# Adaptive graph layers on one Trainium2 core: 16 batches of layer 3 projected during neighbour selection, masks and statistics reordered, low parts shared with GpSimd

**Profiler page.** How to read it: one execution, slowest core, us unless ns; L and a number is a source line. 1 busy time by engine, 2 the same in 40 slices (tenths; PEclk the granted TensorE clock), 3 DMA queues, 4 the chain that set the end, 5 groups by cost and what they waited for, 6 DMA issues and landing times. The chain is left out here.

```text
span 1469.2 us, 30223 instructions
## 1 busy us (share of the span) xinstructions
PE 1314.1 (89%) x8890; PEld 730.2 (50%) x8920; DVE 1104.4 (75%) x2202; ACT 820.0 (56%) x1364; POOL 562.5 (38%) x864
## 2 busy tenths in 40 slices
PE   6689978999999499999999999999829963999997
PEld 2255554555555255555555555555405642555554
DVE  0498787888888558887888888887759877676665
ACT  4634345777777434555544555555443432677776
POOL 0100126777778401222222222222320010688887
PEclk9899978999999799999999999999959995999999
DMA  9756100000000111111122111111014520122222
GB/s 326 254 173 216 66 8 1 2 0 0 0 0 0 29 29 30 30 30 30 29 39 40 35 29 29 29 29 30 1 49 155 188 69 1 37 85 79 79 81 98
DMA packets 106078, 89.36 MB, mean 61 GB/s; under 512 B 70828, under 2 KB 70956, under 8 KB 106024
## 3 DMA queue, kind: packets, MB, share of 16 engines
q1 hardware_dynamic: 105832, 88.62, 20.2%
q0 software_dynamic: 192, 0.07, 0.0%
HBM read 54.86 MB, written 17.04 MB: 49 GB/s over the span
## 5 line engine op out<-in xcount | busy, mean ns | idle before, releaser
L538 PE MATMUL pair<-unit_lo,unit_hi 128*128 128x512 f16 x512 | 178.0, 385 | 25.5 <-ACT unit_hi L584 22.3
L584 ACT ACTIVATE unit_hi<-kept 128x512 f16<-128x512 f32 x128 | 79.6, 631 | 120.4 <-DVE kept L562 75.8
L1728 POOL TENSOR_TENSOR sq_lo<-sq,sq_hi 128x512 f16<-128x512 f32 x60 | 69.4, 1157 | 191.5 <-ACT sq_hi L1511 191.5
L542 PE MATMUL diag<-unit_hi 128*128 128x128 f16 x512 | 113.2, 221 | 0.0
L540 PE MATMUL pair<-unit_hi 128*128 128x384 f16 (+2 forms) x384 | 106.3, 277 | 0.0
L1260 POOL TENSOR_TENSOR x_all<-x_all,t 128x512 f32 (+1 forms) x64 | 81.2, 1269 | 50.8 <-ACT t L1164 41.2
L562 DVE TENSOR_TENSOR kept<-x_all,sim 128x512 f32<-128x512 f32 x128 | 81.2, 687 | 25.9 <-DMA sim<-rn_rows 25.2
L1292 PE MATMUL po<-an_h,xwh 128*128 128x512 f16 x256 | 98.0, 383 | 0.0
L1293 PE MATMUL po<-an_l,xwh 128*128 128x512 f16 x256 | 98.0, 383 | 0.0
L1294 PE MATMUL po<-an_h,xwl 128*128 128x512 f16 x256 | 97.8, 382 | 0.0
L1087 PE MATMUL po<-an_h,xwh 128*128 128x512 f16 x256 | 97.8, 382 | 0.0
(11 more groups left out here) (374 smaller groups left out, 4102.7 us busy)
## 6 DMA issues: line engine op xcount, KB each, us to landing
sim<-rn_rows SPq DMA_DIRECT2D x128, 256.0 KB, 3.6
x_all<-in_x_dram SPq DMA_DIRECT2D x16, 1024.0 KB, 14.2
out_dram<-x_all SPq DMA_DIRECT2D x64, 256.0 KB, 2.0
weights_a<-in_L_gnn_W_lang_dram SPq DMA_DIRECT2D x1, 1024.0 KB, 11.6
weights_b<-in_L_gnn_W_grav_dram SPq DMA_DIRECT2D x1, 1024.0 KB, 8.1
weights_a<-in_L_gnn_W_O_dram SPq DMA_DIRECT2D x1, 1024.0 KB, 10.3
an_h<-in_L_gnn_W_V_dram SPq DMA_DIRECT2D x1, 512.0 KB, 6.0
an_l<-in_L_gnn_W_V_dram SPq DMA_DIRECT2D x1, 512.0 KB, 7.8
```

What stands on the lines that cost most here:

```text
L538: nc.tensor.matmul(pair[i][:], stat, lo[:, r, :], start=first, stop=False, skip_group_check=True)
L542: last = nc.tensor.matmul(diag[:, i * P:(i + 1) * P], stat, stat, start=(first and i == 0), stop=final, skip_group_check=True)
```

**Timings so far.**

| | before |
|---|---|
| median of 3 runs | 1471.29 us (1470.66 to 1471.39) |
| the profiled execution's own time | 1471.27 us |
| span in its trace | 1469.2 us |
| PE busy | 1314.1 us, 89% |
| DVE busy | 1104.4 us, 75% |
| ACT busy | 820.0 us, 56% |
| POOL busy | 562.5 us, 38% |
| PE's mean granted clock | 0.951 |

**Computes.**

```python
x = layernorm(x + ada_gcn(x, adj, bias0))     # layer 0
x = layernorm(x + token_mix(x, adj, bias1))   # layer 1: adj * adj with the diagonal
x = layernorm(x + kernel_mix(x, W...))        # layer 2
x = layernorm(x + ada_gcn(x, adj, bias3))     # layer 3

def ada_gcn(xn, weight, bias):                # xn: nodes, batches, features
    x_norm = xn / max(norm(xn, over features), 1e-12)
    mean_sim = einsum('nbl,mbl->nm', x_norm, x_norm) / B
    A = mean_sim where m is among the 153 nearest of n without n itself, else 0
    deg = A.sum(axis=0);  dinv = rsqrt(deg) where deg > 0, else 0
    An = dinv[:, None] * A * dinv[None, :]
    return einsum('sd,sbl->dbl', An, einsum('nbl,lo->nbo', xn, weight)) + bias
```

**Patch.** Both layers. The weight parts, the column scale `SX` (a POOL power before, now an ACT square root and a DVE reciprocal) and in layer 0 the token weights move to the end of `similarity`, on DVE; SP loads `b1` there, behind the two weights, and waits for it:

```diff
+                if tokens:
+                    sp.dma_start(tokens.b1b[:], tokens.b1.partition_broadcast(P)).then_inc(b1_in, 16)
+                    sp.wait_ge(b1_in, 16)
...
+                ch = Chain(dve, weights_r)
+                dve.wait_ge(gmax_all, 1)
+                nc.vector.tensor_scalar(k.s(TMP_A), k.s(NSQ_MAX), 1e-30, None, ALU.max).then_inc(top_r, 1)
+                ch(nc.vector.tensor_scalar(ops.wa_h[:], k.adj[:], k.s(W_ADJ), None, ALU.mult))
+                ch(nc.vector.scalar_tensor_tensor(ops.wa_l[:], k.adj[:], k.s(W_ADJ), ops.wa_h[:], ALU.mult, ALU.subtract))
+                dve.wait_ge(top_root, 1)
+                ch(nc.vector.reciprocal(k.s(TMP_A), k.s(TMP_B)))
+                ch(nc.vector.tensor_scalar(k.s(SX), k.s(TMP_A), S_COL, None, ALU.mult))
+                if tokens:
+                    tokens.on_vector(k, ch)
+                if ahead:
+                    ahead.on_vector(k, ch)
...
+                act.wait_ge(top_r, 1)
+                nc.scalar.activation(k.s(TMP_B), k.s(TMP_A), ACT.Sqrt).then_inc(top_root, 1)
...
+    def on_vector(self, k, ch):
+        nc, w2 = k.nc, self.w2
+        ch(nc.vector.tensor_tensor(w2[:], k.adj[:], k.adj[:], ALU.mult))
+        ch(nc.vector.tensor_tensor(w2[:], w2[:], k.ident[:], ALU.add))
+        ch(nc.vector.tensor_scalar(k.s(TMP_A), k.s(M_ADJ), k.s(M_ADJ), S_W * S_W, ALU.mult, ALU.mult))
+        ch(nc.vector.tensor_scalar(k.s(TMP_B), k.s(TMP_A), 1.0, 1.0 / S_W, ALU.add, ALU.mult))
+        ch(nc.vector.reciprocal(k.s(W_SQ), k.s(TMP_B)))
+        ch(nc.vector.tensor_scalar(k.s(F_L1), k.s(W_SQ), k.s(W_SQ), LN_EPS * S_L1 * S_L1, ALU.mult, ALU.mult))
+        ch(nc.vector.tensor_scalar(self.w2h[:], w2[:], k.s(W_SQ), None, ALU.mult))
+        ch(nc.vector.scalar_tensor_tensor(self.w2l[:], w2[:], k.s(W_SQ), self.w2h[:], ALU.mult, ALU.subtract))
```

In `neighbours` the statistics use half of each row, the 256 columns on the side without the diagonal block, and stand right behind each block's sum; POOL writes the four `work` masks first and the four `sim` masks after; the POOL reduction of `worst` becomes a transposing matmul on PE and a DVE reduction of its one row:

```diff
+                def worst_to_row():
+                    pe.wait_ge(bad_in, 1)
+                    nc.tensor.matmul(dr[0:1, P:2 * P], worst[:], k.ident[:], start=True, stop=True,
+                                     skip_group_check=True).then_inc(bad_row, 1)
+
+                if ahead:
+                    ahead.project(pe, 0)
...
+                        if d == 0:
+                            worst_to_row()
+                    pe.wait_ge(bad_seen, 1)
...
-                    where = dict(compare_op=ALU.not_equal, base=i * P, pattern=[[-1, N]], channel_multiplier=1)
-                    pool.affine_select(out=sim[:, i, :], in_=sim[:, i, :], fill=0.0, **where).then_inc(masked, 1)
-                    pool.wait_ge(masked, 2 * i + 1)
-                    pool.affine_select(out=work[:, i, :], in_=sim[:, i, :], fill=SENT, **where).then_inc(masked, 1)
-                pool.wait_ge(top_r, 1)
-                pool.tensor_tensor(k.s(TMP_A), k.s(TMP_A), k.s(HALF), ALU.pow).then_inc(sx_r, 1)
-                pool.wait_ge(bad_in, 1)
-                pool.partition_all_reduce(worst[:], worst[:], P, RMAX).then_inc(bad_all, 1)
...
+                    pool.affine_select(out=work[:, i, :], in_=sim[:, i, :], fill=SENT, **off_diagonal(i)).then_inc(open_r, 1)
+                for i in range(C):
+                    pool.wait_ge(st, i + 1)
+                    pool.wait_ge(open_r, i + 1)
+                    pool.affine_select(out=sim[:, i, :], in_=sim[:, i, :], fill=0.0, **off_diagonal(i)).then_inc(masked, 1)
+                pool.tensor_scalar(k.s(TMP_A), k.s(SX), k.s(W_ADJ), S_EVAC, ALU.mult, ALU.mult).then_inc(scale_r, 1)
+                if tokens:
+                    tokens.on_pool(k, pool)
...
-                ch(nc.vector.tensor_scalar(wa_h[:], k.adj[:], k.s(W_ADJ), None, ALU.mult))
-                ch(nc.vector.scalar_tensor_tensor(wa_l[:], k.adj[:], k.s(W_ADJ), wa_h[:], ALU.mult, ALU.subtract))
-                nc.vector.tensor_scalar(k.s(TMP_A), k.s(NSQ_MAX), 1e-30, None, ALU.max).then_inc(top_r, 1)
-                for i in range(C):
-                    dve.wait_ge(masked, 2 * i + 1)
-                    nc.vector.bn_stats(bns[:, i, :], sim[:, i, :]).then_inc(st, 1)
+                    beside = slice(N // 2, N) if i < C // 2 else slice(0, N // 2)
+                    nc.vector.bn_stats(bns[:, i, :], sim[:, i, beside]).then_inc(st, 1)
...
-                dve.wait_ge(bad_all, 1)
-                ch(nc.vector.tensor_scalar(flag[:], worst[:], 4.5, None, ALU.is_gt))
+                dve.wait_ge(bad_row, 1)
+                nc.vector.tensor_reduce(top1[0:1, :], dr[0:1, P:2 * P], axis=AX_X, op=ALU.max).then_inc(bad_seen, 1)
+                dve.wait_ge(bad_seen, 1)
+                ch(nc.vector.tensor_scalar(flag[0:1, :], top1[0:1, :], 4.5, None, ALU.is_gt))
```

Layer 3 alone. `EarlyProjections` projects batches 0 to 15 inside `neighbours`: PE multiplies in fp32 with a weight scaled beforehand, ACT copies the bank to fp16 (high), PE subtracts that from the bank with a minus identity, ACT copies the rest (low):

```diff
+class EarlyProjections:
+
+
+
+    COUNT = 16
...
+    def begin(self, k, first, banks):
+        self.k = k
+        self.projected, self.hi_r, self.less_hi, self.lo_r = (k.sem(n) for n in (
+            "early_projected", "early_hi", "early_less_hi", "early_lo"))
+        self.banks = [first] + [banks[(b - 1) % C] for b in range(1, self.COUNT)]
+
+    def project(self, pe, b):
+        need(pe, self.lo_r, b - C + 1)
+        for c in range(C):
+            cs = slice(c * P, (c + 1) * P)
+            last = self.k.nc.tensor.matmul(self.banks[b][:, cs], self.k.X[:, b, cs], self.w[:], start=(c == 0), stop=False,
+                                           skip_group_check=True)
+        last.then_inc(self.projected, 1)
+
+    def subtract(self, pe, b):
+        pe.wait_ge(self.hi_r, b + 1)
+        self.k.nc.tensor.matmul(self.banks[b][:], self.minus[:], self.hi[:, b, :], start=False, stop=True,
+                                skip_group_check=True).then_inc(self.less_hi, 1)
+
+    def take_hi(self, act, b):
+        act.wait_ge(self.projected, b + 1)
+        self.k.nc.scalar.activation(self.hi[:, b, :], self.banks[b][:], ACT.Copy).then_inc(self.hi_r, 1)
+
+    def take_lo(self, act, b):
+        act.wait_ge(self.less_hi, b + 1)
+        self.k.nc.scalar.activation(self.lo[:, b, :], self.banks[b][:], ACT.Copy).then_inc(self.lo_r, 1)
```

On PE `project` of batch 0 stands ahead of the transposes, the rest behind them and ahead of the degrees; on ACT the copies stand around the square root and the counts:

```diff
+                if ahead:
+                    for b in range(1, ahead.COUNT + 1):
+                        if b < ahead.COUNT:
+                            ahead.project(pe, b)
+                        ahead.subtract(pe, b - 1)
+                        if b == 8:
+                            worst_to_row()
+                    pe.wait_ge(bad_seen, 1)
...
+                if ahead:
+                    for b in range(3):
+                        ahead.take_hi(act, b)
+                        if b > 0:
+                            ahead.take_lo(act, b - 1)
                 act.wait_ge(st, 2 * C)
                 nc.scalar.activation(delta[:], mvs[:, :, 1], ACT.Sqrt).then_inc(sd_r, 1)
-                act.wait_ge(masked, 2 * C)
+                act.wait_ge(open_r, C)
...
+                    if ahead and it == 0:
+                        ahead.take_lo(act, 2)
+                    if ahead and it == 1:
+                        ahead.take_hi(act, 3)
+                    if ahead and it == 2:
+                        ahead.take_lo(act, 3)
+                if ahead:
+                    for b in range(4, ahead.COUNT + 1):
+                        if b < ahead.COUNT:
+                            ahead.take_hi(act, b)
+                        if b > 4:
+                            ahead.take_lo(act, b - 1)
```

In both `propagate` functions the low parts are split between POOL (0, 1) and DVE (2, 3), rows are scaled by the full factor at once, and `po` of batch 0 waits for one chunk at a time. In layer 3 the steps skip `xh`, `xl`, `px`, `xwh` and `xwl` for the first 16 batches:

```diff
+        def projects(s, lag):
+
+            return s.live(lag) and not (isinstance(s.i, int) and s.at(lag) < H)
...
-                    if s.live(0):
+                        act.wait_ge(an_all, 1)
+                    if projects(s, 0):
                         b, r = s.at(0), s.slot(0)
-                        settle(act, xw_d, b - 1, k.idle["act"])
+                        settle(act, xw_d, b - 1 - H, k.idle["act"])
...
+                    ch(nc.vector.tensor_scalar(degc[:, 1, :], degc[:, 0, :], k.s(SAN), None, ALU.mult))
+                    for i in range(C):
+                        scaled_rows(i)
+                    for i in range(C // 2, C):
+                        dve.wait_ge(an_hi, i + 1)
+                        nc.vector.tensor_tensor(an_l[:, i, :], sim[:, i, :], an_h[:, i, :], ALU.subtract).then_inc(an_lo, 1)
...
+                def first_rest():
+                    for i in range(C // 2):
+                        pool.wait_ge(an_hi, i + 1)
+                        pool.tensor_tensor(an_l[:, i, :], sim[:, i, :], an_h[:, i, :], ALU.subtract).then_inc(an_lp, 1)
+
                 def step(s):
+                    if isinstance(s.i, int) and s.i == 2:
+                        first_rest()
...
-                        pe.wait_ge(an_lo, C)
...
+                        early = isinstance(b, int) and b < H
+                        wh_b, wl_b = (ahead.hi[:, b], ahead.lo[:, b]) if early else (wh[:, r], wl[:, r])
...
+                            if isinstance(b, int) and b == 0:
+                                pe.wait_ge(*((an_lp, c + 1) if c < C // 2 else (an_lo, c + 1 - C // 2)))
```

242 lines of the change are left out of this document (114 added, 128 removed).

**Outcome.** New time over old: 0.9877, so faster.

The changed kernel takes 1453.39 us (median of 4 runs, 1451.42 to 1456.19) against 1471.34 for the kernel before: ratio 0.9877, interval 0.9861 to 0.9893, 17.95 us less. The forecast was 1454.5. The profiled execution is the fastest of the four, 1451.42 us with a span of 1449.4.

What follows compares the result with a forecast made beforehand. PE, busy nearly everywhere, bounds the kernel, so only its waits or instructions taken off it give time. Layer 3 (−3.8 − 6.0 − 8.8 + 0.6 = −18.0) and layer 0 (+1.2) give −16.8: 1454.5 us, range 1449.5 to 1463.

Steps and rivals of the forecast that it cites:

- Early batches: Layer 3's selection: PE finishes early projections at 1229.3, 0.9 after degrees could start; two batches at low clock; threshold −2.1.
- Degrees: Layer 3: the 16 degree matmuls take 3.7 us, rows coming block by block, ending at 1233.0 instead of 1236.85: −3.8.
- From the degrees to `po`: Layer 3: `po` of batch 0 starts 8.2 us after the degrees instead of 14.38; −6.0 taken.
- Steady part: Layer 3's pipeline: 13 fewer projections behind `po` of batch 0, −8.8; POOL's pace over 16 batches costs +0.6.
- Layer 0: Whole layer: row loads +3.3, `neighbours` +1.0, `propagate` −3.1, together +1.2 us.
- `b1`: Layer 0's row loads: SP's wait for this load delays the next row blocks, +3.3 us (bounds 0 to +4).
- The selection: Layer 0's `neighbours`: PE waits 1.6 for `worst`, but POOL's reduction is gone; net +1.0 us (−2 to +2).
- C: Rival: the clock falls again before layer 3's degrees, which take 7.0 instead of 3.7 us; 1457.8 us, chance 0.10.
- B: Rival: the clock stays at 1.2 GHz in layer 3's early batches; 1468.6 us, chance 0.12.
- D: Rival: layer 0's two waits, for `b1` and `worst`, are hidden, −4.3; 1450.2 us, chance 0.08.
- F: Rival: POOL's pace is worse than 3.07 us in the first 16 batches, 0.4 a batch; 1461 us, chance 0.05.
- E: Rival: the worst row misses by over 4.5, forcing the 19 rounds, 94 us a layer; about 1549 us, chance 0.03.

Runs made afterwards that it cites:

- Run 4: Changed kernel with all four low parts on DVE, none on POOL, in both layers; 1455.0 us, 0.9887 of the kernel before.
- run 5: Changed kernel with PE waiting for all four low parts ahead of the first propagation, instead of chunk by chunk; 1456.2 us, 0.9899 of the kernel before.
- run 3: Changed kernel without early projections in layer 3, all 64 batches projected in the pipeline; 1471.5 us, 1.0001 of the kernel before.
- run 1: Changed kernel, `b1` load not waited for until `similarity` ends; 1452.6 us. Its groups: kernels with and without that wait among layer 0's row blocks.
- run 6: Changed kernel with 8 early batches in layer 3 instead of 16; 1463.3 us, 0.9948 of the kernel before.
- run 8: Changed kernel with PE's pauses in layer 3 filled by matmuls whose data nothing uses; 1455.2 us, 0.9894 of the kernel before.
- run 11: Changed kernel with layer 0 exactly as in the kernel before, layer 3 as changed; 1452.8 us, 0.9890 of the kernel before.

**Why the prediction was right.**

*Early batches: right.* PE was free at 1228.06 and DVE's rows allowed the degrees at about 1227.1: 1.0 late, where 0.9 was forecast. Three batches instead of two ran wholly or in part at the low level (1.91, 1.47 and 1.46 us for eight records), and the threshold came 2.5 us earlier behind the copy, not 2.1.

*Degrees: right in the sum, for another reason.* −3.6 from the copy to their end, −3.8 forecast. They took 4.31, not 3.7, because the clock fell inside them, not because rows came late. This repeats: 3.95 to 4.48 in the nine profiles with 16 or 18 early batches and no filling.

*From the degrees to `po`: right in size.* 8.30 against 8.2. The chain was the forecast one: rows 5.59 us after the degrees (5.5 forecast), the first low part 1.13 on POOL (1.27). But the step did not say what lets `po` follow it, and named the sharing only. Run 4 gives the sharing nothing, run 5 gives the waits by chunk 2.4, and run 3 shows that without early batches the start moves by 1.0 only: the first cause is that no projection stands ahead of `po`.

*Steady part: −9.24, forecast −8.8 + 0.6.* The +0.6 for POOL's pace was wrong: its additions came 2.57 apart. In the first 16 batches DVE has no `xl` and `xwl` to do, and POOL's small operation `rstd` took 0.22 us where it took 0.74 in the earlier trace rows's stretch (at 1269.19). It took 0.74 again at 1276.04, beside DVE's first `xl` (1275.95). That the one slows the other is argued from this and not tested.

*Layer 0: +1.2 forecast, −0.04 in the profiles (A and B); that −0.04 depends on which two executions were profiled.* `b1`: +3.9 in this pair, 3.6 in the means of run 1's groups, against +3.3. The selection: ACT's `wg_h` came 1.3 later behind the copy, +1.0 forecast. Propagation from the broadcast on: −3.5 against −3.1. The rest is the degrees, which the sum had at no change: 5.01 instead of 6.99. They took 6.99, 5.05 and 6.43 in runs 3, 6 and 8, with the same layer 0, so how much of the −2.0 is the change's own is open. In the four profiles of this layer 0 A and B are 163.9 in the mean, in the two of the kernel before's (before and run 11) 162.0: a loss of some 2 us, within the scatter. Run 11 shows no gain of layer 0; whether it costs 1 or 2 us stays open.

*The sum: −16.8 forecast, −17.95 in the medians, −19.8 in the profiles.* Layer 3's −18.0 against −18.9 is no luck, since D and E repeat within 0.2 and 0.5 us. That the total came within 1.1 us is partly luck: the profiled execution lies 2 us below its median, and layer 0's share changes by more than that from one execution to the next.

Of the rivals, C happened by half (the clock fell in the middle of the degrees), B held for about three batches, D and F did not happen, and no profile has the 19 rounds of E.

**What to carry to other kernels.**

Work put into an engine's wait pays more than its own time if the next piece runs at a faster clock for it and if it no longer stands at the head of a pipeline: the 16 projections are 10.9 us of PE's work at 0.68 each, and without them the time was 18.1 longer (run 3), 15.8 of it in layer 3's two stages. Reordering that saves a few microseconds on one path can be spent by one misplaced wait in a queue that everything passes: 3.1 us in layer 3 against 3.6 for a 256 KB load with its wait. When two engines share a job, time a part of it alone first. And before a microsecond in a stage is given to an edit, look at the same stage in kernels that share its program: layer 0's degrees took 5.01 to 6.99 us there.
